# Ratio attention with k of one head in SBUF, loaded in pieces, and a new order of matmuls

**Trace summary.** How to read it: one execution, slowest core, us unless ns; L and a number is a source line. 1 busy time by engine, 2 the same in 40 slices (tenths; PEclk the granted TensorE clock), 3 DMA queues, 4 the chain that set the end, 5 groups by cost and what they waited for, 6 DMA issues and landing times. The chain is left out here.

```text
span 4877.3 us, 146762 instructions
## 1 busy us (share of the span) xinstructions
PE 4565.6 (94%) x49548; PEld 2192.2 (45%) x49548; DVE 3791.8 (78%) x5638; ACT 3444.5 (71%) x4607; POOL 3152.6 (65%) x2078
## 2 busy tenths in 40 slices
PE   7689999999999999999999999589998998999899
PEld 4333333333333333333333333257775436667543
DVE  6879999999999999999999999566664326776433
ACT  5579989899899899899899898145554224555422
POOL 5789999999999999999999999122221002222110
PEclk9889999999999999999999999799999999999999
DMA  4421011011101101110110100400000000000000
GB/s 139 160 41 29 16 30 28 18 28 29 31 15 29 31 15 29 30 28 17 29 30 17 28 18 14 157 26 4 4 4 18 0 0 27 4 4 4 1 13 22
DMA packets 147335, 142.19 MB, mean 29 GB/s; under 512 B 62937, under 2 KB 123521, under 8 KB 144001
## 3 DMA queue, kind: packets, MB, share of 16 engines
q1 hardware_dynamic: 147072, 138.35, 12.1%
HBM read 92.05 MB, written 46.14 MB: 28 GB/s over the span
## 5 line engine op out<-in xcount | busy, mean ns | idle before, releaser
L696 POOL TENSOR_TENSOR y<-y 128x1024 f32<-128x1024 f32 x1408 | 2632.6, 1895 | 146.3 <-ACT y L796 146.2
L832 DVE TENSOR_TENSOR wt<-ps_n,y 128x512 f32<-128x512 f32 x4096 | 2538.0, 684 | 203.2 <-PE ps_n L714 83.9
L796 ACT ACTIVATE y<-ps_d 128x1024 f32<-128x1024 f32 x2048 | 1998.7, 1024 | 254.4 <-PE ps_d L714 237.4
L714 PE MATMUL ps_n<-qr,kr 96*32 96x512 bf16 x16384 | 1435.4, 381 | 24.1 <-issue 23.9
L714 PE MATMUL ps_d<-qf,kf 96*32 96x512 bf16 x16408 | 1250.3, 380 | 6.7 <-ACT y L796 0.4
L730 PE MATMUL ps_o<-wt,v_pair 128*32 128x512 f32 x8200 | 1071.2, 596 | 6.5 <-DVE osb L820 0.8
L714 PEld LDWEIGHTS ps_n<-qr,kr 96*32 96x32 bf16 x16384 | 431.1, 94 | 871.5 <-DVE wt L832 607.3
L714 PEld LDWEIGHTS ps_d<-qf,kf 96*32 96x32 bf16 x16408 | 427.1, 96 | 621.5 <-issue 276.2
L804 ACT ACTIVATE y<-y 128x1024 f32<-128x1024 f32 x640 | 673.9, 1053 | 0.0
L1318 ACT ACTIVATE wa_pr<-wa_sm,wa_mn 128x256 f32<-128x256 f32 x512 | 255.2, 500 | 324.4 <-DVE wa_mn L1401 324.4
L1145 POOL TENSOR_TENSOR wa_u<-wa_u,wa_vs 128x256 f32<-128x256 f32 x64 | 46.8, 731 | 660.1 <-DVE wa_vs L1369 660.1
(11 more groups left out here) (155 smaller groups left out, 4075.9 us busy)
## 6 DMA issues: line engine op xcount, KB each, us to landing
qk_part<-p SPq DMA_DIRECT2D x48, 512.0 KB, 3.4
value_groups<-osb SPq DMA_DIRECT2D x512, 32.0 KB, 1.6
og<-value_groups SPq DMA_DIRECT2D x32, 512.0 KB, 7.6
qf<-qk_part SPq DMA_DIRECT2D x768, 16.0 KB, 1.6
qr<-qk_part SPq DMA_DIRECT2D x768, 16.0 KB, 1.6
kf<-qk_part SPq DMA_DIRECT2D x96, 128.0 KB, 4.6
kr<-qk_part SPq DMA_DIRECT2D x96, 128.0 KB, 7.4
xn<-in_L_attn_x SPq DMA_DIRECT2D x8, 512.0 KB, 4.8
```

Of the source, the lines that this page charges most:

```text
L696: nc.gpsimd.tensor_tensor(y[:, r], y[:, r], y[:, r], ALU.mult).then_inc(sq_pool, 1)
L714: mm = nc.tensor.matmul(out[COLS * g:COLS * (g + 1)], stationary[:, at + COLS * g:at + COLS * (g + 1)], moving, start=True, stop=True)
L796: nc.scalar.activation(y[:, u % YRING], ps_d[:, u % 2], ACT.Abs_reciprocal_sqrt).then_inc(rsqrt_done, 1)
L832: nc.vector.tensor_tensor(wt[:, tile % WRING, :], ps_n[:, tile % NRING, :], y[:, u % YRING, tile % 2, :], ALU.mult).then_inc(w_ready, 1)
```

**Starting point.**

| | us |
|---|---|
| time before, median of 3 runs | 4883.2 (4881.33 to 4885.29) |
| the profiled execution's own time | 4879.12 |
| its span | 4877.3 |
| TensorE (PE) busy | 4565.6 (94%) |
| VectorE (DVE) busy | 3791.8 (78%) |
| ScalarE (ACT) busy | 3444.5 (71%) |
| GpSimd (POOL) busy | 3152.6 (65%) |
| attention, first to last denominator | 265.3 to 3039.7 |

**Computes.**

```python
q = elu(q) + 1; k = elu(k) + 1
rot_q = apply_rope(q); rot_k = apply_rope(k)
attn_num = einsum('bhid,bhjd->bhij', rot_q, rot_k)
attn_denom = einsum('bhid,bhjd->bhij', q, k)
attn_weights = attn_num / attn_denom
out = einsum('bhij,bhjd->bhid', attn_weights, v)
```

**Modification.**

- kf and kr hold k of one head in place of two. The next head's k is loaded over it in four pieces of 1024 keys, each with a semaphore of its own, as soon as the last body of the head has passed the eight tiles of that piece.
- TensorE's program is one loop of two bodies; the outer loop over pairs of heads is gone. Each body waits for each piece of k ahead of its first denominators.
- One load of q or k takes six DMAs in place of twelve: the three parts lie in one DRAM tensor, and the 96 rows are written in groups of three, two and one parts.
- AHEAD is 4 in place of 3, and a quad's matmuls go numerator, denominators, numerator, denominators, two numerators, values. ACT squares the units 2, 4, 8, 12 and 14 in place of 1, 4, 7, 10 and 13.
- In the projection ahead of it two semaphores are merged into others.

```diff
-AHEAD = 3
+AHEAD = 4
+PIECES = 4
-ACT_SQ = (1, 4, 7, 10, 13)
+ACT_SQ = (2, 4, 8, 12, 14)
...
-        kf = sb("kf", [KROWS, 2, N], BF16)
+        kf = sb("kf", [KROWS, N], BF16)
...
-        LOADS = 16 * 2 * len(QPART)
+        LOADS = 16 * 2 * 3
+        KCOLS = N // PIECES
+        KUNITS = UNITS // PIECES
...
             def load(dst, order, qk, row, col, n, done):
                 for f in range(2):
-                    for g, part in enumerate(order):
-                        rows = parts[part][2 * (2 * f + qk):2 * (2 * f + qk) + 2].rearrange("m p n -> (m p) n")
-                        sp.dma_start(dst[f][g * E:(g + 1) * E, :], rows[ds(row, E), ds(col, n)]).then_inc(done, 16)
...
+                    rows = parts[:, 2 * (2 * f + qk):2 * (2 * f + qk) + 2].rearrange("t m p n -> t (m p) n")
+                    at = 0
+                    for k, group in enumerate((3, 2, 1)):
+                        if order is QPART:
+                            src = rows[0:group, ds(row, E), ds(col, n)]
+                        else:
+                            src = rows[k:k + 1, ds(row, E), ds(col, n)].broadcast_to([group, E, n])
+                        sp.dma_start(dst[f][at:at + group * E, :], src).then_inc(done, 16)
+                        at += group * E
+
+            def load_k(row, p):
+                at = p * KCOLS
+                load((kf[:, at:at + KCOLS], kr[:, at:at + KCOLS]), KPART, 1, row, at, KCOLS, k_loaded[p])
...
+            def next_k(h, row, p):
+                used = sp.snap(h * (NC * TILES) + ((NC - 1) * TILES + (p + 1) * (TILES // PIECES)))
+                sp.wait_ge(num_done, used)
+                load_k(row, p)
...
-                if more:
-                    sp.wait_ge(num_done, h * (NC * TILES) + 1)
-                    sp.wait_ge(k_loaded, h * LOADS + LOADS)
-                    load_k(h + 1, 1 - par)
...
+                if more:
+                    nxt = sp.snap(h * E + E)
+                    next_q(six, 0, nxt, 0)
+                    store(six, row, par, (NC - 2) * CH)
+                    for p in range(PIECES):
+                        next_k(h, nxt, p)
+                    next_q(seven, 1, nxt, CH)
...
+            def den(slot, u, k_ready):
+                if u % KUNITS == 0:
+                    pe.wait_ge(k_loaded[u // KUNITS], k_ready)
                 for j in (0, 1):
...
                 for quad in range(QUADS):
                     tile, u = GROUPS * quad, 2 * quad + AHEAD
-                    numerator(nt, par, slot, tile)
+                    numerator(nt, slot, tile)
                     ahead(u)
-                    numerator(nt, par, slot, tile + 1)
-                    numerator(nt, par, slot, tile + 2)
+                    numerator(nt, slot, tile + 1)
                     ahead(u + 1)
-                    numerator(nt, par, slot, tile + 3)
+                    numerator(nt, slot, tile + 2)
+                    numerator(nt, slot, tile + 3)
...
-            with pe.Fori(0, H // 2) as h2:
-                for par in range(2):
-                    h = pe.snap(h2 * 2 + par)
-                    with pe.Fori(0, NC // 2 - 1) as i2:
-                        for slot in range(2):
-                            body(h, i2, par, slot, False)
-                    for slot in range(2):
-                        body(h, NC // 2 - 1, par, slot, slot == 1)
+                den(0, u, LOADS)
+            with pe.Fori(0, BODIES // 2) as i:
+                for slot in range(2):
+                    body(i, slot)
```

More of the change, by code:

```diff
@@ L54 @@
 ONE = 1
-PROJECT = ("c_loaded ident_loaded x_loaded0 x_loaded1 wmod_loaded wmod_rest_loaded bout_loaded mean_loaded eps_loaded w_loaded b_loaded swap_loaded tab_loaded0 tab_loaded1 "
+PROJECT = ("c_loaded ident_loaded x_loaded0 x_loaded1 wmod_loaded wmod_rest_loaded bout_loaded mean_loaded w_loaded b_loaded tab_loaded0 tab_loaded1 "
     "x_turned xT_kept hsum_ready mean_done cen_ready sq_ready sqsum_ready var_done ln_done rstd_ready h_ready silu_exp silu_step silu_done "
@@ L163, in store @@
                 sp.wait_ge(s[f"part{n + 1}_{NAME[kind]}"], 2 * i + 2)
-                sp.dma_start(parts[n][kind * QK:(kind + 1) * QK, :, i * CH:(i + 1) * CH].rearrange("m p n -> p m n"),
+                sp.dma_start(parts[n, kind * QK:(kind + 1) * QK, :, i * CH:(i + 1) * CH].rearrange("m p n -> p m n"),
                              (p1, p2, p3)[n][:, kind]).then_inc(s[f"stored{n + 1}_{NAME[kind]}"], 16)
@@ L171, in _ @@
             sp.dma_start(c.mean_w[:], a["k_mean"]).then_inc(s["mean_loaded"], 16)
-            sp.dma_start(c.eps[:], a["k_eps"]).then_inc(s["eps_loaded"], 16)
+            sp.dma_start(c.eps[:], a["k_eps"]).then_inc(s["mean_loaded"], 16)
             sp.dma_start(w[:], a["L0_attn_w_qkv"].rearrange("(h p) n -> p h n", p=P)).then_inc(s["w_loaded"], 16)
@@ L175, in _ @@
             sp.dma_start(bv[:], a["L0_attn_b_qkv"][2 * D:3 * D].partition_broadcast(P)).then_inc(s["b_loaded"], 16)
-            sp.dma_start(swap[:], a["k_swap"]).then_inc(s["swap_loaded"], 16)
+            sp.dma_start(swap[:], a["k_swap"]).then_inc(s["w_loaded"], 16)
             load_tables(0)
@@ L329, in _ @@
             turn_x(0)
-            pe.wait_ge(s["mean_loaded"], 16)
+            pe.wait_ge(s["mean_loaded"], 32)
             mean(0)
@@ L335, in _ @@
             variance(0)
-            pe.wait_ge(s["w_loaded"], 16)
+            pe.wait_ge(s["w_loaded"], 32)
             pe.wait_ge(s["mod_kept"], 2)
@@ L348, in _ @@
             pe.wait_ge(s["bias_kept"], 2)
-            pe.wait_ge(s["swap_loaded"], 16)
             for i in range(0, NC + 1):
@@ L435, in _ @@
             square(0)
-            act.wait_ge(s["eps_loaded"], 16)
+            act.wait_ge(s["mean_loaded"], 32)
             logarithm(0)
@@ L588, in ratio_attention @@
         qf = sb("qf", [KROWS, 2, CH], BF16)
-        kf = sb("kf", [KROWS, 2, N], BF16)
+        kf = sb("kf", [KROWS, N], BF16)
         qr = sb("qr", [KROWS, 2, CH], BF16)
-        kr = sb("kr", [KROWS, 2, N], BF16)
+        kr = sb("kr", [KROWS, N], BF16)
         y = sb("y", [P, YRING, 2, CH])
@@ L598, in ratio_attention @@
         ps_o = t.enter_context(nc.psum_tensor("ps_o", [P, CH], F32))
-        k_loaded = sem("k_loaded")
+        k_loaded = [sem(f"k_loaded{p}") for p in range(PIECES)]
         q_loaded = [sem("q_loaded0"), sem("q_loaded1")]
@@ L630, in load, with load_q @@
                 for f in range(2):
-                    for g, part in enumerate(order):
-                        rows = parts[part][2 * (2 * f + qk):2 * (2 * f + qk) + 2].rearrange("m p n -> (m p) n")
-                        sp.dma_start(dst[f][g * E:(g + 1) * E, :], rows[ds(row, E), ds(col, n)]).then_inc(done, 16)
[L635 to L639, removed]
+                    rows = parts[:, 2 * (2 * f + qk):2 * (2 * f + qk) + 2].rearrange("t m p n -> t (m p) n")
[10 more added lines that the diff above has]
+                load((kf[:, at:at + KCOLS], kr[:, at:at + KCOLS]), KPART, 1, row, at, KCOLS, k_loaded[p])
+            def load_q(row, col, slot):
+                load((qf[:, slot], qr[:, slot]), QPART, 0, row, col, CH, q_loaded[slot])
             def store(n, row, par, col):
@@ L662, in head @@
                         store(n, row, par, sp.snap(i * (2 * CH) + slot * CH))
-                for slot in range(2):
[L664 to L674, removed]
+                six, seven = sp.snap(h * NC + (NC - 2)), sp.snap(h * NC + (NC - 1))
+                if more:
[5 more added lines that the diff above has]
+                    next_q(seven, 1, nxt, CH)
+                else:
+                    sp.wait_ge(q_loaded[0], BODIES // 2 * LOADS)
+                    sp.sem_inc(q_loaded[0], LOADS)
+                    sp.wait_ge(k_loaded[0], H * LOADS)
+                    sp.sem_inc(k_loaded[0], LOADS)
+                    store(six, row, par, (NC - 2) * CH)
+                store(seven, row, par, (NC - 1) * CH)
             load_q(0, 0, 0)
-            load_k(0, 0)
+            for p in range(PIECES):
+                load_k(0, p)
             load_q(0, CH, 1)
@@ L716, in by_columns, with numerator @@
                 return mm
-            def den(par, slot, u):
+            def den(slot, u, k_ready):
+                if u % KUNITS == 0:
+                    pe.wait_ge(k_loaded[u // KUNITS], k_ready)
                 for j in (0, 1):
-                    mm = by_columns(ps_d[:, u % 2, j, :], kf[:, par], (2 * u + j) * P, qf[:, slot])
+                    mm = by_columns(ps_d[:, u % 2, j, :], kf, (2 * u + j) * P, qf[:, slot])
                 mm.then_inc(den_done, 1)
-            def numerator(nt, par, slot, tile):
+            def numerator(nt, slot, tile):
                 pe.wait_ge(w_ready, nt + (bank_before(tile) + 1 + W0))
-                by_columns(ps_n[:, tile % NRING, :], kr[:, par], tile * P, qr[:, slot]).then_inc(num_done, 1)
+                by_columns(ps_n[:, tile % NRING, :], kr, tile * P, qr[:, slot]).then_inc(num_done, 1)
             def values(quad):
```

(36 more changed lines are left out.)

**Effect.** New time over old: 0.982, so faster.

The changed kernel takes 4792.76 us (median of 4 runs, 4790.89 to 4796.33), against 4882.46 us for the kernel before in the same comparison: the ratio is 0.982, with a 95% interval of 0.9805 to 0.9836. The profiled execution took 4794.25 us, and its span is 4792.4 us. Before, the span was 4877.3 us, so the two traces differ by 84.9 us, and that is what they can explain.

A forecast was written before the change was run, and what follows sets the result against it. The prediction took TensorE to bound the attention stage, with DVE, ACT and POOL close behind. Its terms summed as 4883 - 46 - 32 - 6 = 4799 us; it predicted 4800 us, 4768 to 4845.

The forecast's parts named there:

- The body: Attention stage: one body falls from 21.34 to 20.98 us, 0.36 less, over 128 bodies 46 us.
- two stalls: In the attention body: DVE waiting for POOL's squares (79.0 us), TensorE for ACT's denominator bank (72.5 us); both should mostly go.
- the row of TensorE's waits for ACT: Attention profile: TensorE waits 72.5 us for ACT to free a denominator bank, counted among the body's missing 0.6 us.
- 16.3 bodies: Attention, a 347 us stretch: the number of bodies said to have run while DVE was busy 325, ACT 317, POOL 330.
- The squares' places: Attention quads: all of ACT's squares move behind a quad's second unit, where ACT has room; part of the 46 us.
- The loop: TensorE's outer loop of eight bodies: its seven stops (23.9 us) go, 4.5 us each with refill, 32 us.
- The start: First attention matmul: with a quarter of k and half the loads it should start 6 us earlier.
- k of the next head in pieces costs nothing later: Attention: later k pieces are issued some ten tiles ahead of their use and cost nothing.
- The rival that ended slower: Attention: k pieces 5 us late at 15 heads, ACT holding TensorE 0.3 us more; 4958 us, chance of slower 0.04.
- The sum of 84 us: Whole kernel: the savings of 46 us in the bodies, 32 at the loop and 6 at the start.

**Why the prediction was right.**

The prediction was 4800 us within 4768 to 4845; measured were 4792.8. The main cause of the gain is twofold. First, one unit more lead of the denominators, with ACT's squares placed to suit it, took 0.30 us from each of 128 bodies (one head and 512 queries each; 21.342 to 21.045 us, 38 us); 0.23 of it is a quad of four tiles that fell from 2.82 to 2.59 us, as ACT no longer squares between the quad's two denominators. Second, a TensorE loop short enough that its program is not fetched again took away seven stops (37.6 us with what follows each). Putting the lead, the squares' places and the order of matmuls back alone brought the body to 21.334 us and the time to 4836.9 us; putting the long loop back alone brought seven stops and 4842.6 us.

- **The body, 46 us forecast, 38 measured.** The forecast was 0.36 us less in a body; it was 0.30. It named two stalls and said that both should mostly go: DVE waiting for POOL's squares, and TensorE waiting for ACT to free a denominator bank. Both went. DVE waited for POOL in 121 places before and in none after; TensorE's wait of 0.54 us for ACT stood in nearly every body before, in a quad of 2.82 us that now takes 2.59. The second was the larger: 0.23 us of a body, while the quad with DVE's wait fell by 0.02 us, and by 0.10 with the old order of matmuls. That both parts of the change were needed is shown by runs. With the lead one unit shorter and the squares equally well placed, the body was 21.350 us and DVE waited 0.50 us for POOL in 121 bodies.
- **What was read wrongly in it.** The prediction took the row of TensorE's waits for ACT, 72.5 us, as a loss of that size. It is idle time of the weight load's own queue, which runs beside the matmuls. Of the 0.54 us of a wait, the quad lost 0.23, some 29 us in all bodies, and after the change the row still has 68.1 us, in 257 places, with a body 0.30 us shorter. It also counted 16.3 bodies in a stretch of 347 us; its 5120 matmuls are 16.0 bodies of 320, as the stretch holds a stop. Nothing in the sum rests on that.
- **The order of the matmuls.** The prediction gave it no price, and it brought nothing: with the old order alone, in one run, the body was 21.016 us, 0.03 us shorter.
- **The squares' places.** The prediction put them "behind the second unit of a quad, where ACT has room", as part of the same gain. That was right, and the places weigh more than it said. With the old places and the new lead the body was 22.353 us and the kernel 4967.5 us (one run), slower than before the change, since three squares then stood between the two denominators of a quad.
- **The loop, 32 us forecast, 37.6 measured.** The prediction had 4.5 us a stop, and it was 5.4. The stop itself was 3.0 to 4.0 us; what follows is the refill of the other engines, and behind five of the seven a lower granted clock (0.62 to 0.82 in 9 us). The prediction named the long loop without saying how it stops TensorE, and the run with the long loop alone shows it: 190 instruction packets in the attention and seven stops with it, 6 packets and no stop with the loop of two bodies. That a stop is the wait for such a packet is read from the two coming and going together.
- **The start, 6 us forecast.** The first denominators came 8.8 us earlier behind the stage's beginning, but the first copy of ps_o followed 3.0 us later than before, as TensorE then waited for a piece and began with little ahead; 5.8 us remain. The size was right, and the reason was not complete. The prediction expected this from "a quarter of k and half the loads", but the loads got slower: with all of k waited for, the first denominators came at 271.28 us, later than the 265.28 of before. The gain comes from the quarter alone. The 24 smaller DMAs of a whole k took 16.5 us to issue in that run, from 244.39 to 260.84 us; the 12 of before took 5.5 us.
- **k of the next head in pieces costs nothing later.** This held. TensorE's matmuls waited in the attention 0.3 us for k beyond the first pieces, and the intervals at the heads' ends are at most 0.8 us above the median.
- **The rival that ended slower**, pieces 5 us late at 15 heads and ACT 0.3 us behind, did not come about: its first half would show as long intervals, and none is over 21.9 us.

The sum of 84 us so stands against 38 + 37.6 + 5.8 = 81.4 us. The two traces differ by 84.9. The rest is outside the change: the stage began 4.1 us earlier, and the part behind the attention was 2.3 us shorter, less some 3 us of slightly longer intervals after the change. Most of the earlier beginning is a spread between executions. Across the changed kernel and six variants of it, with the same projection ahead, it fell at 239.8 to 240.3 us in four and at 243.3 to 243.5 us in three. The lower value goes with a granted clock of 0.98 to 1.00 in the first 60 us, the higher with 0.95. The kernel before began at 244.1 us, also with 0.95; whether the 0.6 us or more between it and the three come from the projection's merged semaphores was not tried.

**What to carry to other kernels.**

Where four engines run within some per cent of one another, ask how far ahead the producer of a chain runs, and set the place of each extra operation by the slots of the engine that it shares; the two belong to one choice: here the lead alone cost 175 us against both, and the places alone brought nothing. Look for a small count of equal stops with nothing to wait for at the back edge of an outer loop, beside the packets of the instruction queue, and keep the loop that repeats most the only one. A wait is a loss only if the bottleneck's own operations come later for it: compare the intervals of its repeating work, not the sums of waits.

**What the runs showed of the hardware.**

- **TensorE's long loop was fetched again on each turn, the short one was not.** 190 instruction packets of some 16.4 KB (3.11 MB) in the attention with an outer loop of eight turns, about 24 a turn, against 6 packets in all with 64 turns of two bodies. TensorE stood still for 3.0 to 4.0 us at each of seven back edges. Most packets come with no stop: from 265 to 611 us of the kernel before 22 were moved with none, and 2 more from 611 to 616 us, around the first stop. The Trainium skill (Runtime: NRT & Kernel Launch, Instruction fetch mechanics) says that a refill block is 16 KiB, which agrees with 16.4 KB a packet, and that a taken branch to a page outside a window of two pages stalls until that page is fetched, which agrees with the stops. The inner branches of the same programs, to two bodies back, showed no stop, though at 24 packets for eight bodies two bodies are an estimated six blocks. Where the page's two pages and this differ, the measurement decides: TensorE held at least the loop of two bodies.
- **A lower clock behind a stop, but not behind each.** In the 9 us after the second stop of the kernel before, the granted clock was 0.81 in the mean, a mixture of the two levels of 1.2 and 2.4 GHz (0.5 and 1.0), while behind the first stop it stayed at 1.00. Behind the seven stops in order it was 1.00, 0.81, 1.00, 0.82, 0.81, 0.69 and 0.62, and the intervals that hold them are 25.55, 26.43, 25.52, 27.14, 27.25, 27.83 and 27.25 us: the two without a lower clock are the shortest. TensorE had been busy for 21.90 of the 22 us before the second stop. The stretches are before the second stop, the stop, and behind it:

```profile
935.00:957.00 22.00, 21.90 (x340) 8.66 (x333) 20.98 (x36) 20.47 (x22) 21.22 (x13) 1.00 0.08 18
957.00:961.00 4.00, 1.01 (x16) 0.11 (x7) 1.24 (x3) 1.99 (x3) 3.42 (x2) 1.00 0.09 16
961.00:970.00 9.00, 8.97 (x112) 4.05 (x115) 6.45 (x11) 5.57 (x6) 5.35 (x4) 0.81 0.11 24
```

- **DMAs with groups of parts as their outermost dimension were slower ones.** With three, two or one parts as the slowest dimension, each DMA of k (32 to 96 KB) took 0.67 us to issue at the median, where one part (128 KB) took 0.37 us. A whole k is 24 such DMAs in place of 12. They moved 74 to 82 GB/s with the 16 engines 0.26 to 0.30 busy, where the old loads moved 133 to 135 GB/s with the engines full. The Trainium skill (DMA: Bandwidth & Descriptors, Rules for kernel authors) says that an outermost dimension of fewer than 16 (one of size 1 isn't counted) confines a DMA to at most so many engines. The low busy share agrees, but it does not prove this, as the issues alone held the loads back: 1536 KB issued in 16.5 us are 95 GB/s. The two were not tried apart.
